# Slot mixture: partial sums crossed by ScalarE, maxima from the copied rows, and one of eight slot copies on VectorE

### Which function is being tuned?

```python
x = x + _L2_ffn_ref(_layernorm(x, axis=-1), L2_ffn_phi, L2_ffn_W, L2_ffn_b)

def _L2_ffn_ref(x, phi, W, b):          # x (32, 64, 128) as (B, S, D)
    logits = jnp.einsum('bmd,dnp->bmnp', x, phi)
    dispatch = jax.nn.softmax(logits, axis=0)
    bsz, m, n, p = logits.shape
    combine = jax.nn.softmax(logits.reshape(bsz, m, n * p), axis=-1).reshape(bsz, m, n, p)
    slots = jnp.einsum('bmd,bmnp->bnpd', x, dispatch)
    y = jnp.einsum('bnpd,nde->bnpe', slots, W) + b[None, :, None, :]
    out = jnp.einsum('bnpd,bmnp->bmd', y, combine)
    return out
```

### What does the change do?

The sums' halves are crossed by two ScalarE copies between partitions (`cross_part`) instead of a matmul (`swap_part`); `take_total` is split from `invert`. In rounds 2 to 7 the running maxima read the copied rows in `spread` instead of PSUM, so TensorE's logits and first slot matmuls wait for ScalarE's copies alone; VectorE runs the running maxima two tiles ahead of the tokens' maxima, takes the first ahead of the reciprocal, and adds the last mix of the round before after all of them. In rounds 1 to 6 VectorE copies the second group's slots (`take_second`).

```diff
...
         part = st.sb("part", [128, SC])
-        total = st.sb("total", [128, SC])
+        total, cross = st.sb("total", [128, SC]), st.sb("cross", [128, SC])
         inv = st.sb("inv", [128, SC])
...
         comb_done, low_done, exp_done = st.sem("comb_done"), st.sem("low_done"), st.sem("exp_done")
-        sum_step, part_done, part_swapped = st.sem("sum_step"), st.sem("part_done"), st.sem("part_swapped")
+        sum_step, part_done, part_crossed = st.sem("sum_step"), st.sem("part_done"), st.sem("part_crossed")
         total_done, inv_done, share_done = st.sem("total_done"), st.sem("inv_done"), st.sem("share_done")
         turn_done, turn_taken = st.sem("turn_done"), st.sem("turn_taken")
-        slot_done, slot_taken = st.sem("slot_done"), st.sem("slot_taken")
+        slot_done, slot_taken, slot_second = st.sem("slot_done"), st.sem("slot_taken"), st.sem("slot_second")
         expert_done, expert_taken = st.sem("expert_done"), st.sem("expert_taken")
...
         quarter = lambda k: slice(4 * k, 4 * k + 4)
+        by_vector = lambda u: u % 8 == 1 and 0 < u // 8 < I - 1
+        seconds = lambda u: sum(by_vector(v) for v in range(u))
         wide = lambda v: v[:].unsqueeze(1).broadcast_to([128, 4, SC])
...
                     pe.wait_ge(logit_taken, 8 * j + k - 1)
-                    if j >= 2 and k >= 3:
-                        pe.wait_ge(high_step, 7 * j + k - 2)
                 elif j >= 2:
-                    pe.wait_ge(slot_taken, 8 * (j - 1))
+                    slots_taken(8 * (j - 1))
                 elif j == 1:
...
 
-            def swap_part(j):
-                pe.wait_ge(part_done, j + 1)
-                if j:
-                    pe.wait_ge(total_done, j)
-                nc.tensor.matmul(swap_ps[:, 1, :], core.halves[:], part[:], start=True, stop=True).then_inc(part_swapped, 1)
+            def slots_taken(u):
+                pe.wait_ge(slot_taken, u - seconds(u))
+                if seconds(u):
+                    pe.wait_ge(slot_second, seconds(u))
 
...
                 if g:
-                    pe.wait_ge(slot_taken, u)
+                    slots_taken(u)
                 else:
                     pe.wait_ge(logit_taken, min(8 * i + 16, 8 * I))
-                    if 1 <= i < I - 1:
-                        pe.wait_ge(high_step, 7 * i + 14)
                 for tt in range(2):
...
                     pe.wait_ge(W_in[i % 2], 64 * (i // 2 + 1))
-                pe.wait_ge(slot_taken, u + 1)
+                slots_taken(u + 1)
                 if u:
...
             turn(0, 1)
-            swap_part(0)
             for k in range(2, 7):
...
                     mix(i - 1, 6)
-                    swap_part(i)
                 if i and ahead:
...
 
+            def cross_part(j):
+                act.wait_ge(part_done, j + 1)
+                if j:
+                    act.wait_ge(total_done, j)
+                nc.scalar.activation(cross[0:64, :], part[64:128, :], ACT.Copy)
+                nc.scalar.activation(cross[64:128, :], part[0:64, :], ACT.Copy).then_inc(part_crossed, 1)
+
             def exp_comb(j, k):
...
             exp_spread(0, 3)
-            for k in range(4, 8):
-                take_logits(1, k)
+            take_logits(1, 4)
+            take_logits(1, 5)
+            cross_part(0)
+            take_logits(1, 6)
+            take_logits(1, 7)
             for i in range(I):
                 ahead = i + 1 < I
+                if i:
+                    cross_part(i)
                 if i and ahead:
...
                 for g in range(8):
-                    take_slots(i, g)
+                    if not by_vector(8 * i + g):
+                        take_slots(i, g)
                     if g == 0:
...
         def _(dve):
-            def heighten(j, k, own):
+            def heighten(j, k):
+                here = spread[j % 2][:, 2 * k:2 * k + 2, :]
+                dve.wait_ge(logit_taken, 8 * j + k + 1)
                 if k == 1:
...
                         dve.wait_ge(tall_done, j)
-                    nc.vector.tensor_tensor(high[:], spread[j % 2][:, 0:2, :], own, ALU.max).then_inc(high_step, 1)
+                    nc.vector.tensor_tensor(high[:], spread[j % 2][:, 0:2, :], here, ALU.max).then_inc(high_step, 1)
                 elif k:
                     dve.wait_ge(high_step, 7 * j + k - 1)
-                    nc.vector.tensor_tensor(high[:], high[:], own, ALU.max).then_inc(high_step, 1)
+                    nc.vector.tensor_tensor(high[:], high[:], here, ALU.max).then_inc(high_step, 1)
 
...
 
-                here = spread[j % 2][:, 2 * k:2 * k + 2, :]
                 dve.wait_ge(logit_taken, 8 * j + k + 1)
-                if j >= 2:
-                    heighten(j, k, slot_ps[k % 2][:])
-                nc.vector.tensor_reduce(own[:, j, 2 * k:2 * k + 2], here, AX.X, ALU.max, negate=True).then_inc(own_done, 1)
+                nc.vector.tensor_reduce(own[:, j, 2 * k:2 * k + 2], spread[j % 2][:, 2 * k:2 * k + 2, :], AX.X, ALU.max,
+                                        negate=True).then_inc(own_done, 1)
                 if j < 2:
-                    heighten(j, k, here)
-
-            def conclude(j):
+                    heighten(j, k)
+
+            def conclude_slots(j):
                 dve.wait_ge(high_step, 7 * j + 7)
...
                 nc.vector.tensor_tensor(tall[:], high[:, 0, :], high[:, 1, :], ALU.max).then_inc(tall_done, 1)
+
+            def conclude_tokens(j):
                 dve.wait_ge(own_done, 8 * j + 8)
...
                     if j:
-                        dve.wait_ge(part_swapped, j)
+                        dve.wait_ge(part_crossed, j)
                     nc.vector.tensor_tensor(part[:], low[:, 0, :], low[:, 1, :], ALU.add).then_inc(part_done, 1)
 
+            def take_total(j):
+                dve.wait_ge(part_crossed, j + 1)
+                nc.vector.tensor_tensor(total[:], part[:], cross[:], ALU.add).then_inc(total_done, 1)
+
+            def take_second(i):
+                dve.wait_ge(slot_done, 8 * i + 2)
+                dve.wait_ge(expert_done, 16 * i - 2)
+                for h in range(2):
+                    last = nc.vector.tensor_copy(slots[(8 * i + 1) % 3][:, h], slot_ps[h][:])
+                last.then_inc(slot_second, 1)
+
             def invert(j):
-                dve.wait_ge(part_swapped, j + 1)
-                nc.vector.tensor_tensor(total[:], part[:], swap_ps[:, 1, :], ALU.add).then_inc(total_done, 1)
                 dve.wait_ge(total_done, j + 1)
...
                 survey(0, k)
-            conclude(0)
+            conclude_slots(0)
+            conclude_tokens(0)
             take_peak(0)
...
             add_up(0, 3)
+            take_total(0)
             invert(0)
...
                     add(i - 1, 6)
+                    take_total(i)
+                    if ahead:
+                        heighten(i + 1, 1)
                     invert(i)
                 if i and ahead:
-                    survey(i + 1, 0)
-                    survey(i + 1, 1)
+                    for k in range(2, 8):
+                        heighten(i + 1, k)
+                        if k == 7:
+                            conclude_slots(i + 1)
+                        survey(i + 1, k - 2)
+                    survey(i + 1, 6)
+                    survey(i + 1, 7)
+                    conclude_tokens(i + 1)
                 if i:
                     add(i - 1, 7)
-                if i and ahead:
-                    for k in range(2, 8):
-                        survey(i + 1, k)
-                    conclude(i + 1)
+                if by_vector(8 * i + 1):
+                    take_second(i)
                 if not ahead:
...
                     if i == 0 and g == 1:
-                        conclude(1)
+                        conclude_slots(1)
+                        conclude_tokens(1)
                     if g >= 2:
...
```

### Where does the old version spend its time?

The page is one execution under the profiler, slowest core; times in us unless marked ns, Lnnn a source line. Parts: engine busy times, 40 slices in busy tenths (PEclk is TensorE's granted clock), DMA queues, the critical chain, the costliest instruction groups (busy, mean ns, idle before and its releaser), DMA issues. The chain is left out here.

```text
span 977.9 us, 28764 instructions
## 1 busy us (share of the span) xinstructions
PE 846.0 (87%) x11577; PEld 636.2 (65%) x11577; DVE 715.9 (73%) x1700; ACT 577.5 (59%) x1328; POOL 425.1 (43%) x286
## 2 busy tenths in 40 slices
PE   5687998996579799799868999999999998978988
PEld 4555548885356568345646878878787877744567
DVE  5896878986543344899786858586776859889974
ACT  5564445775244453577686484756748484347874
POOL 4012206851456654597105343343516263619810
PEclk9698999999599999999988999999999999999999
DMA  7420004002511113000100000000100100000001
GB/s 226 128 88 1 1 1 188 2 2 56 206 42 47 42 41 107 1 2 2 55 1 2 29 3 29 4 29 3 29 20 12 31 2 3 3 2 1 2 2 44
DMA packets 27999, 36.36 MB, mean 37 GB/s; under 512 B 7163, under 2 KB 21692, under 8 KB 27102
## 3 DMA queue, kind: packets, MB, share of 16 engines
q1 hardware_dynamic: 22174, 28.11, 8.8%
q0 software_dynamic: 2496, 5.12, 1.9%
q10 hardware_dynamic: 3200, 1.31, 0.5%
HBM read 27.25 MB, written 7.27 MB: 35 GB/s over the span
## 5 line engine op out<-in xcount | busy, mean ns | idle before, releaser
L2218 DVE TENSOR_TENSOR soft_outs<-soft_expert_ps,soft_bias 128x512 f32<-128x512 f32 x128 | 87.3, 689 | 77.1 <-PE soft_expert_ps L1936 75.3
L1936 PE MATMUL soft_expert_ps<-soft_W,soft_slots 128*32 128x128 f32 x4096 | 126.2, 276 | 2.4 <-DVE soft_outs L2218 2.4
L1936 PEld LDWEIGHTS soft_expert_ps<-soft_W,soft_slots 128*32 128x32 f32 x4096 | 109.7, 111 | 21.5 <-issue 21.3
L2028 ACT ACTIVATE soft_slots<-soft_slot_ps 128x512 f32<-128x512 f32 x128 | 69.3, 596 | 65.1 <-PE soft_slot_ps L1922 65.1
L1039 POOL TENSOR_TENSOR l_prob<-l_prob,l_inv 128x1024 f32<-128x1024 f32 x48 | 91.2, 1900 | 32.6 <-DVE l_inv L1193 32.0
L2113 POOL TENSOR_TENSOR l_ring<-l_ring,soft_inv 128x1024 f32<-128x1024 f32 x15 | 35.1, 2368 | 104.7 <-DVE soft_inv L2211 54.6
L1883 PE MATMUL soft_slot_ps<-phi,xnT 128*128 128x256 f32 x256 | 67.7, 400 | 9.6 <-ACT soft_spread L2016 6.4
L1950 PE MATMUL soft_mix_ps<-soft_outs,soft_combT 128*32 128x128 f32 x2048 | 67.8, 273 | 2.1 <-DVE soft_acc L2234 2.1
L2113 POOL TENSOR_TENSOR soft_spread<-soft_spread,soft_inv 128x1024 f32<-128x1024 f32 x16 | 37.3, 2366 | 70.7 <-DVE soft_inv L2211 70.7
L1178 DVE TENSOR_REDUCE l_under<-l_score 128x16 f32<-128x1024 f32 x48 | 58.1, 1209 | 11.7 <-PE l_score L1262 6.3
L1883 PEld LDWEIGHTS soft_slot_ps<-phi,xnT 128*128 128x128 f32 x256 | 46.8, 197 | 20.7 <-ACT soft_spread L2016 7.2
(11 more groups left out here) (474 smaller groups left out, 2178.4 us busy)
## 6 DMA issues: line engine op xcount, KB each, us to landing
moe_w<-in_moe_W SPq DMA_DIRECT2D x2, 2048.0 KB, 10.0
soft_W<-in_soft_W SPq DMA_DIRECT2D x16, 256.0 KB, 2.6
kept<-early SPq DMA_DIRECT2D x1, 2048.0 KB, 6.3
l_keys<-in_moe_b SPq DMA_DIRECT2D x1, 2048.0 KB, 8.7
l_asked<-kept SPq DMA_DIRECT2D x1, 2048.0 KB, 13.1
x_tok<-in_x SPq DMA_DIRECT2D x4, 256.0 KB, 4.0
ctxT<-in_ctxT SPq DMA_DIRECT2D x1, 1024.0 KB, 7.6
moe_rows<-xn_tok SPq DMA_DIRECT2D x4, 256.0 KB, 3.5
```

The lines of the kernel that those rows point to most:

```text
L1936: last = nc.tensor.matmul(expert_ps[c][32 * j:32 * j + 32, h, tt, :], slots[u % 3][:, h, tt, 128 * c + 32 * j:128 * c + 32 * j + 32], W[i ...
L2028: last = nc.scalar.activation(slots[u % 3][:, h], slot_ps[h][:], ACT.Copy)
L2218: nc.vector.tensor_tensor(outs[u % 3][:, c].rearrange("p h t d -> p (h t) d"), expert_ps[c][:].rearrange("p h t d -> p (h t) d"), bias[i % ...
```

### How long did it take before?

| | |
|---|---|
| median of 3 runs | 980.13 us |
| the profiled execution, its span | 979.69 us, 977.9 us |
| granted TensorE clock over the span | 0.96 |
| busy: TensorE matmul | 846.0 us (87%) |
| busy: VectorE | 715.9 us (73%) |
| busy: ScalarE | 577.5 us (59%) |
| busy: GpSimd | 425.1 us (43%) |
| bias additions (VectorE, L2218) | 87.3 us busy, 75.3 us of idle time ahead of them ended by the experts' matmuls |
| slot copies (ScalarE, L2028) | 69.3 us busy, 65.1 us of idle time ahead of them ended by the slot matmuls |
| logits (TensorE, L1883) | 67.7 us busy, 9.6 us idle ahead, 6.4 of them ended by ScalarE's logit copies |

### What was predicted before the run?

The prediction took TensorE's swap and its waits at six round-start boundaries of the slot mixture as the cost to remove: 2.1 us each, 12.6 us, less 2.0 us at the start, net 10.6 us, so 969.5 us, range 966.0 to 975.5.

### What happened to the run time?

Slower: a run takes 3.2% more time than it did.

The changed kernel takes 1013.03 us (median of four runs, 1011.76 to 1015.95) against 980.24 us before (median of four): a ratio of 1.0323, with a 95% interval of 1.0296 to 1.0349. The forecast was 969.5 us; the change cost 32.8 us where a gain of 10.6 us was expected. The profiled execution took 1011.76 us, its span is 1009.6 us.

The account below looks back on a forecast made before the run.

Parts of the forecast that it names:

- pairs of logits wait only for ScalarE's copies ... the first slot matmuls no longer wait for VectorE: At each round-start boundary, TensorE's waits for the running maximum go: about 0.8 us at logits, 0.6 us before slot matmuls.
- two copies of that size cost about 1.4 us and fit in that hole: VectorE copies the second group's slots in 3.54 us of idle time before its first bias addition; slots ready 2.2 us sooner.
- The crossing on ScalarE: At the mixture's start ScalarE waits for a partial sum; its logit copy and the turns behind come about 2 us later.
- The three savings of a boundary (0.6, 0.8 and 0.6 us): Per boundary: swap leaving TensorE 0.6 us, logits' waits 0.8, first slot matmuls' wait 0.6; counted as 2.1 us, six times.
- a slower end, at 990.5 us: VectorE paces the boundary: six times 1.4 us of copies and 2 us at the start not hidden; slower given 0.05.

### Why was the prediction wrong?

**The main cause.** At six boundaries (the start of a round, where TensorE makes the next round's logits) VectorE takes the running maximum over the tiles of these logits. Since the change both operands of that maximum lie in SBUF, and VectorE does it while GpSimd multiplies the slots' weights by the inverse of their sums, in SBUF too. There such a maximum takes 2.23 to 2.26 us in place of 0.69: at the start of the third round four of them stand 2.77 us apart beside four multiplications of 2.74 us, and the next one, after the last multiplication, takes 0.68 us. With the multiplication cut to 16 of 256 columns, and all else of the change in place, the kernel took 967.15 us in place of 1013.03; the kernel before with the same cut did not move (a ratio of 0.9996). With the maxima from memory put alone into the kernel before, it took 1022.27 us, a ratio of 1.0405. So this one change of operand explains the loss.

The Trainium skill, on the page "SBUF — State Buffer", section "Who interferes with whom", says that a VectorE instruction with two SBUF inputs contends with a GpSimd instruction that reads SBUF, that the port pair behind this is an exclusive lock, and that the issue order decides who blocks. This case's traces agree: one maximum for each multiplication, the maxima at 2.25 us, and the multiplications at a median of 2.79 us in place of 2.37, so that GpSimd waited for VectorE in turn. The same section says that an instruction with at most one SBUF input does not contend outside the two-port modes; the reductions, 0.67 us beside the multiplications, and the maxima from PSUM, 0.69 us beside them before the change, agree.

**The failed step: "pairs of logits wait only for ScalarE's copies ... the first slot matmuls no longer wait for VectorE".** These were the savings that the forecast counted. Both halves are true, and TensorE came to the first slot matmuls 1.3 us sooner (11.38 against 12.70 us from the first logits). But the sum put the move of the maxima's operand to SBUF at nothing on VectorE's side, and did not ask when the joined maximum (the two halves of the running maximum put together, on which TensorE's next matmul waits) would be ready. The 36 maxima between 530 and 880 us took 62.4 us in place of 24.7. The joined maximum then came some 5 us after TensorE asked for it, six times, 31.8 us in all, and behind the wait the granted clock was 0.50 (the 1.2 GHz level) in place of 1.00, so that at the third round's start the next experts' matmuls took 3.37 in place of 1.95 us. Over the six boundaries the swap of the joined maximum (1.22 us in place of 0.60), the slot matmuls (2.08 in place of 1.13) and the experts' matmuls (2.02 to 3.37 in place of 1.95) behind the wait cost some 14 us more, an estimate from these durations. With the 31.8 us that makes about the 45.9 us that the cut of the multiplication gave back.

**The step "two copies of that size cost about 1.4 us and fit in that hole".** VectorE was to copy the second group's slots in 3.54 us of its idle time, so that those slots would be ready 2.2 us sooner. The size was right: the copies took 1.28 us. They were no cause of the loss: with the multiplication cut to 16 columns they are all there, and the third group starts 16.69 us after the boundary's first logits in place of 18.61, so 1.9 us sooner.

**The crossing on ScalarE.** The forecast took off 2 us at the start of the mixture, where ScalarE now crosses the partial sums ahead of its next logit copy. The two crossing copies took 0.41 us each, and VectorE waited for them once, 0.9 us in the first round. Counted from the mixture's first logits (480.30 us before, 481.32 after), the logit copy behind them came 2.1 us later (28.35 in place of 26.26 us), as forecast, and the first slot matmuls 1.4 us later (33.44 in place of 31.99). But the fourth group came only 0.3 us later, and the next round's logits 1.6 us sooner (69.93 in place of 71.50). So the delay did not reach the end, and this term should not have been taken off the sum.

**The sum.** With the multiplication cut to 16 of 256 columns the change gives 14.0 us (967.15 against 981.1 us for the kernel before, measured beside it), where 10.6 us was forecast. That is near, but not term by term. The three savings of a boundary (0.6, 0.8 and 0.6 us) add up to 2.0 us, and 2.1 was counted. The 0.8 and 0.6 us were put down to waits for the running maximum, 8.4 us at six boundaries; with the maxima read from PSUM again and the cut of the multiplication kept, the kernel took 971.23 us, only some 4 us more, and from the first logits to the first slot matmuls 12.21 us in place of 11.38. And the 2 us at the start were not lost. Whether the change gives as much with the full multiplication is not shown. The prediction had a way to a slower end, at 990.5 us: VectorE paces the boundary, through its slot copies and the 2 us at the start. VectorE did pace it, but through the standing maxima, which that price left out; the copies stayed in the run of 967.15 us, which lost nothing.

**It could have been read beforehand.** In the first rounds of the kernel before, the running maximum already had both operands in SBUF, and at the start of round 0 one of them meets a multiplication of GpSimd. The timeline there, and below it the one of the last round:

```profile
512.32 2.35 POOL L2113 TENSOR_TENSOR l_ring<-l_ring,soft_inv 128x1024 f32<-128x1024 f32 x1 [43.69 <-DVE l_ring L2183]
...
512.75 2.47 DVE L2144 TENSOR_TENSOR soft_high<-soft_high,soft_spread 128x512 f32<-128x512 f32 x1
...
515.74 0.68 DVE L2144 TENSOR_TENSOR soft_high<-soft_high,soft_spread 128x512 f32<-128x512 f32 x1
```

```profile
822.95 9.30 POOL L2113 TENSOR_TENSOR soft_spread<-soft_spread,soft_inv 128x1024 f32<-128x1024 f32 x4 [18.21 <-DVE soft_inv L2211]
823.21 2.13 DVE L2241 COPY soft_token<-soft_sums 128x16 f32<-128x16 f32 x1
...
825.38 2.28 DVE L2244 TENSOR_TENSOR soft_token<-soft_token,soft_scale 128x16 f32<-128x16 f32 x1
...
832.32 0.18 DVE L2246 TENSOR_TENSOR soft_token<-soft_token,soft_sums 128x16 f32<-128x16 f32 x1
```

In round 0 the very operation of the change takes 2.47 us beside the multiplication and 0.68 us after it. In the last round operations of 128x16 take 2.13 to 2.29 us while GpSimd does its four multiplications, and 0.18 us as soon as they have ended. The first of these is a copy and the others are operations with two operands, all from SBUF to SBUF; the running maxima of rounds 2 to 7, with one operand in PSUM, ran beside the multiplications at 0.69 us. The PSUM operand had kept them apart from GpSimd.

**What PSUM operands would have kept.** With the maxima read from PSUM and the rest of the change in place the kernel took 980.85 us, no gain: the VectorE order of the change ends in a join with two SBUF operands, and that join stood behind the last multiplication for 2.61 us. With the multiplication cut to 16 of 256 columns the same kernel took 971.23 us, with the join at 0.42 us. Whether another order keeps the gain with the full multiplications stays open; it was not tried.

### What carries over to other kernels?

Before an operand of a VectorE operation with two tensor operands moves from PSUM to SBUF, look at what GpSimd does at that time: if it is reading SBUF, price the operation by the end of GpSimd's instruction (here 2.25 us in place of 0.69), not by its own duration. In the trace, look for VectorE operations, small ones above all, that take as long as a GpSimd instruction; they show the collision before the change is made, and they stand under busy time. And count when the last result of the chain is ready (here the joined maximum), not only the waits that were deleted.

### What did the runs show of the hardware?

VectorE and GpSimd took turns by whole instructions: beside four multiplications of GpSimd VectorE did four maxima with both operands in SBUF, each 2.77 us after the one before (608.29, 611.07, 613.84, 616.61), while reductions with one operand in SBUF (0.67 us) and maxima with one operand in PSUM (0.69 us) ran freely beside such multiplications. The size of the VectorE operation mattered little for its time there: 128x16 took 2.28 us, 128x256 took 2.61 us and 128x512 took 2.25 us. An idle stretch of TensorE of some 5 us was followed by a granted clock of 0.50, which made the wait dearer than its own length: the first slot and experts' matmuls after it took 2.08 and 3.37 us in place of 1.13 and 1.95.
